# One block in place of two, with the modulation rows, the gates and the last keys' parts moved

**Profile.** The page is one execution under the profiler, slowest core; times in us unless marked ns, Lnnn a source line. Parts: engine busy times, 40 slices in busy tenths (PEclk is TensorE's granted clock), DMA queues, the critical chain, the costliest instruction groups (busy, mean ns, idle before and its releaser), DMA issues.

```text
span 551.8 us, 18998 instructions; the slowest of 8 cores (547.9 to 551.8 us)
## 1 busy us (share of the span) xinstructions
PE 507.0 (92%) x7842; PEld 215.4 (39%) x7842; DVE 466.5 (85%) x1356; ACT 361.2 (65%) x738; POOL 220.9 (40%) x440
## 2 busy tenths in 40 slices
PE   2799789899999999999999999999999986799995
PEld 2566442233333333333333333333333332355553
DVE  6757758899999999999999999999999237999983
ACT  6298300588888888887878888888888893122220
POOL 4135303523476677566775722332242332221000
PEclk9899965699999999999999999999999997899997
DMA  8833686205144342451532324524420000000000
GB/s 228 277 115 129 171 171 126 56 17 135 56 114 116 87 115 77 111 132 45 114 129 75 115 78 101 141 51 113 130 71 18 2 2 0 0 10 20 10 21 19
DMA packets 22615, 48.27 MB, mean 87 GB/s; under 512 B 4736, under 2 KB 14208, under 8 KB 22528
## 3 DMA queue, kind: packets, MB, share of 16 engines
q1 hardware_dynamic: 20480, 46.90, 31.8%
q0 software_dynamic: 2048, 0.15, 0.3%
HBM read 40.92 MB, written 5.96 MB: 85 GB/s over the span
## 4 chain that ended last, share of the span: by engine, by line
PE 72%; DVE 15%; ACT 4%; DMA 3%; POOL 3%; issue 2%; SPq 0%; DVEq 0%; POOLq 0%; ACTq 0%
PE p_acc L706 21%; PE p_log L694 14%; PE p_log L685 13%; PE p_max L676 9%; PE p_log L720 3%; PE pqk L465 2%; PE p_acc L832 2%; PE p_max L825 2%; DMA k_scr<-part 2%; DVE f_raw L1055 2%; DVE f_raw L1062 1%; DVE f_raw L1064 1%; PE p_log L729 1%; DVE f_raw L1049 1%; DVE f_raw L1060 1%
## 5 line engine op out<-in xcount | busy, mean ns | idle before, releaser
L968 DVE CUSTOM_DVE_ANT_0 part_out<-p_max,sum_tab 128x512 bf16<-128x512 f32 x512 | 323.5, 687 | 26.0 <-PE p_max L676 25.7
L893 ACT ACTIVATE probs<-p_log 128x512 f32<-128x512 f32 x512 | 265.3, 603 | 66.0 <-PE p_log L694 65.5
L676 PE MATMUL p_max<-k_st,q_st 48*32 48x512 f16 x2048 | 188.6, 399 | 3.6 <-DMA q_st<-q_scr 1.8
L685 PE MATMUL p_log<-q_st,k_st 50*32 50x512 f16 x2048 | 161.1, 384 | 0.0
L694 PE MATMUL p_log<-bias_win,pick 64*32 64x512 f16 x2048 | 160.4, 381 | 0.6 <-issue 0.6
L706 PE MATMUL p_acc<-probs,v_st 128*17 128x512 f32 x1024 | 135.9, 601 | 0.2 <-ACT probs L893 0.2
L685 PEld LDWEIGHTS p_log<-q_st,k_st 50*32 50x32 f16 x2048 | 44.1, 91 | 120.2 <-ACT probs L893 107.2
L676 PEld LDWEIGHTS p_max<-k_st,q_st 48*32 48x32 f16 x2048 | 51.5, 91 | 61.5 <-DVE part_max L968 42.1
L1111 POOL DMA_DIRECT2D q_st<-shiftT x64 | 37.0, 578 | 74.4 <-ACT shiftT L883 74.1
L694 PEld LDWEIGHTS p_log<-bias_win,pick 64*32 64x32 f16 x2048 | 52.0, 93 | 21.7 <-issue 2.1
L825 PE MATMUL p_max<-wguT,qT 128*128 128x512 f32 (+1 forms) x96 | 42.1, 591 | 2.3 <-DVE f_raw L1085 1.9
(11 more groups left out here) (118 smaller groups left out, 552.4 us busy)
## 6 DMA issues: line engine op xcount, KB each, us to landing
bias_win<-g_scr SPq DMA_DIRECT2D x64, 190.0 KB, 3.2
sum_tab<-g_scr SPq DMA_DIRECT2D x16, 736.0 KB, 5.5
k_st<-k_scr SPq DMA_DIRECT2D x32, 192.0 KB, 4.3
k_scr<-part SPq DMA_DIRECT2D x8, 384.0 KB, 3.1
q_st<-q_scr SPq DMA_DIRECT2D x32, 96.0 KB, 3.8
X<-in_x SPq DMA_DIRECT2D x4, 512.0 KB, 11.7
q_scr<-part SPq DMA_DIRECT2D x4, 384.0 KB, 3.1
f_raw<-in_w_gu SPq DMA_DIRECT2D x1, 1408.0 KB, 16.1
```

Source lines behind the costliest of these rows:

```text
L676: last = nc.tensor.matmul(p_max[lo:lo + COLS, max_slot(s, x), :], q_st[side:side + STACK, b, at + lo:at + lo + COLS], k_st[side:side + STA ...
L685: nc.tensor.matmul(p_log[lo:lo + COLS, bank_of(i, POS_LOG[kt]), :], k_st[side:side + rows, stack(i), kt * P + lo:kt * P + lo + COLS], q_st ...
L893: nc.scalar.activation(probs[:, kt, :], p_log[:, bank_of(i, POS_LOG[kt]), :], ACT.Exp).then_inc(s_prob, 1)
L968: nc.vector.tensor_tensor_reduce(out=part_out[:, max_slot(s, x), :], in0=p_max[:, max_slot(s, x), :], in1=sum_tab[:, buf(s), at:at + CH], ...
```

**Starting point.**

| | before |
|---|---|
| median of three runs | 554.01 us |
| profiled execution, its own time | 553.69 us |
| its span | 551.8 us |
| TensorE busy | 507.0 us (92%) |
| VectorE busy | 466.5 us (85%) |
| granted TensorE clock, 0 to 57 us | 0.97 |
| granted clock, 57 to 72.6 us | 0.89 |
| granted clock, 72.6 to 88 us, and 88 to 97 us | 0.56, 0.50 |
| granted clock, 120 to 400 us | 1.00 |
| DMA engines' busy share, 72.6 to 88 us | 0.93 |
| the four products with the modulation weights | at 73.87, 77.41, 81.38 and 85.35 us; 1.64, 2.07, 2.08 and 2.08 us |
| the six instructions of `gates` | 93.44 to 102.21 us |

**Task.**

```python
mod = (_silu(L0_c) @ L0_wmod).reshape(L0_c.shape[0], 6, 1, -1)
sa, ca, ga, sb, cb, gb = (mod[:, 0], mod[:, 1], mod[:, 2], mod[:, 3], mod[:, 4], mod[:, 5])
ga = (2 * (ga >= 0) - 1) * jnp.maximum(jnp.abs(ga), 0.25)
gb = (2 * (gb >= 0) - 1) * jnp.maximum(jnp.abs(gb), 0.25)
h = _layernorm(x, axis=-1) * (1 + ca) + sa
x = x + ga * attn(h)        # w_in gives k, v, q; 16 heads of 16; softmax(q k / 4 + bias(i - j)) v
h = _layernorm(x, axis=-1) * (1 + cb) + sb
x = x + gb * ffn(h)         # fp4 in blocks of 16: w_down(silu(w_gate h) * (w_up h))
```

**Modification.** Both stages stand in one block: each engine goes on to its second stage at its own pace, with waits on semaphores where memory is used again. The last chunk's keys are written into the queries' slots of `part`. The four modulation products follow the last values, write `pqk`, and end before the first `max_part`. The gates follow `store_shift(1)` in step 0.

```diff
+            slot_of = lambda g, m: m - FC if g == NCK - 1 else m
...
                         sp.dma_start(scr[f * P:(f + 1) * P, :, at * CH:(at + 1) * CH],
-                                         part[:, m, :, :]).then_inc(s_part[m], 16)
+                                     part[:, slot_of(g, m), :, :]).then_inc(s_part[m], 16)
...
+                            if g == NCK - 1:
+                                act.wait_ge(s_part[m - FC], 16 * NC)
+                            else:
                                 after(act, s_part[m], 16 * g)
...
+                pe.wait_ge(s_rest, first_unit[NCK])
+                pe.wait_ge(s_rep, 1)
+                pe.wait_ge(s_wmod25, 16)
+                for row, piece in ((GA, 2), (GB, 5), (SB, 3), (CB, 4)):
+                    for f in range(FC):
+                        last = nc.tensor.matmul(pqk[row // 2][:, row % 2 * D:(row % 2 + 1) * D], c_rep[:, f, :],
+                                                wmod_sb[:, f, piece * D:(piece + 1) * D],
+                                                start=(f == 0), stop=(f == FC - 1))
+                last.then_inc(s_rowp, 1)
...
             with nc.Block() as block:
                 @block.sync
                 def _(sp):
+                    first_sync(sp)
+
...
                     load_stacks(sp, 1)
                     load_max_table(sp, 1)
+                    sp.wait_ge(s_v, NCK)
+                    sp.wait_ge(s_gpart, 1)
+                    sp.wait_ge(s_rowp, 1)
                     for at in range(0, P, COLS):
                         load_bias(0, at)
...
                 @block.tensor
                 def _(pe):
+                    first_tensor(pe)
+
...
                     for s in range(LEAD):
                         for x in range(ITEMS):
-                            if s == 0 and x % TPC == TPC - 1:
-                                mod_rows(x // TPC)
                             if s == 1 and x == FIRST_SHIFT:
...
                     act.wait_ge(s_rowp, 1)
-                    nc.scalar.copy(mod_row.rearrange("p r d -> p (r d)"),
-                                   p_log[:, 0:2, :].rearrange("p b c -> p (b c)")).then_inc(s_rowc, 1)
+                    for v in range(2):
+                        last = nc.scalar.copy(mod_row[:, 2 * v:2 * v + 2, :].rearrange("p r d -> p (r d)"), pqk[v][:, :])
+                    last.then_inc(s_rowc, 1)
...
+                    dve.wait_ge(s_vst, NCK)
                     nc.vector.memset(p_acc[:, :], 0.0).then_inc(s_setup, 1)
...
                     row_shift(0)
                     store_shift(0)
-                    gates()
                     row_shift(1)
                     for i in range(STEPS):
                         if 1 <= i < STEPS - 1:
                             row_shift(i + 1)
                         if i < STEPS - 1:
                             store_shift(i + 1)
+                        if i == 0:
+                            gates()
                         if i >= OUT_LAG + 1:
                             finish(i - OUT_LAG - 1)
```

More of the change, by code:

```diff
@@ new lines, in first_gpsimd @@
+            def first_gpsimd(pool):
+                nc.gpsimd.memset(k_st[:, :, :], SHIFT_SCALE).then_inc(s_scale, 1)
+                nc.gpsimd.memset(v_st[:, :, :, HD:HD + 1], 1.0)
+                for g in range(NCK):
+                    for j, m in enumerate(chunk_units[g]):
+                        n = first_unit[g] + j
+                        pool.wait_ge(s_hi, n + 1)
+                        nc.gpsimd.tensor_single_scalar(part[:, slot_of(g, m), SMALL(m), :], part[:, slot_of(g, m), 0, :], 1.0 / QK_SCALE,
+                                                       ALU.mult).then_inc(s_lo, 1)
@@ new lines, in first_scalar, with root, bumps, modulate @@
+            def first_scalar(act):
+                act.wait_ge(s_small, 16)
+                nc.scalar.activation(c_act[:], c_raw, ACT.Silu).then_inc(s_silu, 1)
+                for k in range(KD, KG):
+                    nc.scalar.activation(bump[:, k, :], rel, ACT.Square, bias=offs[:, k:k + 1],
+                                         scale=-1.0).then_inc(s_sqa, 1)
+                def root(n):
+                    act.wait_ge(s_var, n + 1)
+                    t0, t1 = (g * TPC for g in ln_groups[n])
+                    nc.scalar.activation(ln_tmp[:, 1, t0:t1], ln_tmp[:, 4, t0:t1], ACT.Sqrt).then_inc(s_sqrt, 1)
+                def bumps(k0, k1):
+                    for k in range(k0, k1):
+                        if k == 0:
+                            act.wait_ge(s_neg, 1)
+                            act.wait_ge(s_sqk, 1)
+                        if k >= KD:
+                            act.wait_ge(s_sqa, k - KD + 1)
+                        nc.scalar.activation(bump[:, k, :], bump[:, k, :], ACT.Exp,
+                                             scale=nsh[:, k:k + 1]).then_inc(s_gexp, 1)
+                def modulate(g):
+                    act.wait_ge(s_tp, g + 1)
+                    act.wait_ge(s_col, 1)
+                    after(act, s_v, g - 1)
+                    lo = 0 if g < NC else 1
+                    for f in range(FC):
+                        last = nc.scalar.activation(hT[:, g % 2, f, lo:2, :].rearrange("p r c -> p (r c)"),
+                                                    pT[f][:, lo:2, :].rearrange("p r c -> p (r c)"), ACT.Identity,
+                                                    bias=mod_col[:, 0, f:f + 1], scale=mod_col[:, 1, f:f + 1])
+                    last.then_inc(s_hT, 1)
+                def keep_values(g):
+                    act.wait_ge(s_v, g + 1)
+                    t0 = (NCK - 1 - g) * TPC
+                    nc.scalar.copy(v_st[:, :, t0:t0 + TPC, 0:HD].rearrange("p h t d -> p t h d"),
+                                   pv.rearrange("p t (h d) -> p t h d", d=HD)).then_inc(s_vst, 1)
+                root(0)
+                root(1)
+                modulate(0)
+                root(2)
+                for g in range(NCK):
+                    units = chunk_units[g]
+                    for j in range(len(units) + 1):
+                        n = first_unit[g] + j
+                        if j == len(units) // 2 and g + 1 < NCK:
+                            modulate(g + 1)
+                        if j < len(units):
+                            m = units[j]
+                            if g == NCK - 1:
+                                act.wait_ge(s_part[m - FC], 16 * NC)
+                            else:
+                                after(act, s_part[m], 16 * g)
+                            act.wait_ge(s_qk, n + 1)
+                            nc.scalar.mul(part[:, slot_of(g, m), 0, :], pqk[n % 2][:, :], gain(m)).then_inc(s_hi, 1)
+                        if j > 0:
+                            m = units[j - 1]
+                            act.wait_ge(s_rest, n)
+                            nc.scalar.mul(part[:, slot_of(g, m), LOW(m), :], rest[:, m, :], QK_SCALE).then_inc(s_mid, 1)
+                            if n - 1 in table_units:
+                                bumps(*table_part(n - 1))
+                    for v in values_of[g]:
+                        keep_values(v)
@@ new lines, in first_vector, with statistics @@
+            def first_vector(dve):
+                link = chain(dve, s_chain1)
+                dve.wait_ge(s_small, 16)
+                link(nc.vector.tensor_single_scalar(nsh[:], sharp, -1.0, ALU.mult))
+                nc.vector.tensor_tensor(nsh[:], sharp, nsh[:], ALU.min).then_inc(s_neg, 1)
+                link(nc.vector.tensor_tensor(bump[:, 0:KD, :], offs[:, 0:KD].unsqueeze(2).broadcast_to((P, KD, GW)),
+                                             rel.unsqueeze(1).broadcast_to((P, KD, GW)), ALU.subtract))
+                nc.vector.tensor_tensor(bump[:, 0:KD, :], bump[:, 0:KD, :], bump[:, 0:KD, :], ALU.mult).then_inc(s_sqk, 1)
+                dve.wait_ge(s_silu, 1)
+                nc.vector.tensor_copy(c_rep[:], c_act[:].unsqueeze(2).broadcast_to((P, FC, P))).then_inc(s_rep, 1)
+                def statistics(n):
+                    g0, g1 = ln_groups[n]
+                    for g in range(g0, g1):
+                        dve.wait_ge(s_x[g], 16)
@@ L426, in _, with table_sum @@
-                @block.tensor
-                def _(pe):
-                    def transposes(g):
-                        pe.wait_ge(s_hn, g + 1)
-                        after(pe, s_hT, g)
+                            last = nc.vector.bn_stats(ln_stat[:, t, :], X[:, t, :])
+                        last.then_inc(s_bn, 1)
+                    dve.wait_ge(s_bn, g1)
+                    ln_statistics(dve, link, g0 * TPC, g1 * TPC, s_var, s_sqrt, n + 1)
+                def table_sum(k0, k1):
+                    for k in range(k0, k1):
+                        dve.wait_ge(s_gexp, k + 1)
+                        if k == 0:
+                            link(nc.vector.tensor_single_scalar(gval[:], bump[:, k, :], amps[:, k:k + 1], ALU.mult))
+                        else:
```

(119 more changed lines are left out.)

258 lines of the change are left out of this document (50 added, 208 removed).

**Effect.** The edit cost 1.1% of the run time.

The changed kernel took 560.26 us (median of four runs, 559.76 to 560.73) against 553.99 us before (552.84 to 564.46). The ratio is 1.011, with a 95% interval of 1.008 to 1.0139: it is slower by about 1%, where 546.5 us and a range of 542.5 to 550 had been forecast.

The account below looks back on a forecast made before the run. TensorE, busy at full clock from about 120 us, was taken as the bound, so only earlier first logits and fewer early stalls count: 0 + 6 + 2 - 0.5 = 7.5 us off 554.0 gives 546.5 us, range 542.5 to 550.

Parts of the forecast that it names:

- the 7.5 us of the forecast: Predicted total gain off 554.0 us: 0 for the first item, 6 for step 0's items, 2 less 0.5 for gates.
- From about 120 us on TensorE is at full clock, and nothing changes.: Rest of the kernel: TensorE busy without gaps at full clock, unchanged, so the change acts only between 57 and 104 us.
- The forecast of the slower side (556 us): Value and modulation products at low clock, first item at 77 us giving back 4 of 6 us, shift rows held 6 us.
- Last keys 4 to 5 us earlier.: Without ScalarE's 4.83 us store wait, last parts, stores and first stacks come sooner; stack load ends near 69, not 73.19 us.
- First item at 73 us, TensorE last.: Start of step 0's items: after values and modulation products, at 71 to 77 us, likeliest 73; no gain against 73.33 us.
- Items of step 0, 6 us.: Without a product among them, four items take 2.45 instead of 3.97 us; four times 1.5 us gives 6, the main term.
- Gates, 2 us less 0.5.: Gates moved behind step 0's store: TensorE's idle of 1.6 to 2.3 us goes, 2 us; 0.5 taken back for thin margin.

**Why the prediction was wrong.**

**The main cause.** The changed kernel measured 560.26 us because on one to three pairs of neighbouring cores (0 and 1, 2 and 3, and so on; a fallen pair, below) the granted TensorE clock fell to 0.81 at about 68 us, among the modulation products, and was back at 1.00 only from about 228 us. From the first to the last copy of the finished sums, an instruction that stands once in each step, a core of a fallen pair took 347.9 us and one that kept 1.00 took 334.5 us in the same execution, and their spans were 558.1 and 542.6 us. TensorE counts as busy for all of the time from 120 to 220 us on both cores, so its busy share does not show the loss; its matmuls do, 1889 against 2092 in these 100 us. That is 10% fewer at a clock that is 19% lower. Where no pair fell, the same kernel took 547.1 to 547.7 us, against 553.3 to 554.0 us for the kernel before on the same chip, a ratio of 0.9885 (0.987 to 0.990). Without the fall some 6 us are saved, near the 7.5 us of the forecast; the fall takes 12 to 13 us. One trace holds it; the other executions of this kernel with a fallen pair have no trace, but all except one show the same mean clocks on it (0.91 to 0.93) and the same time (558.7 to 560.7 us).

**What of the change brings the fall is only partly shown.** The fall is more frequent in the changed kernel (13 of 17 executions against 6 of 34 before; 7 of 11 against 3 of 20 on the two chips that ran both), and it begins about 1 us into the modulation products, which follow the last values at full clock with hardly a break. With those products back among the items it came in 3 of 10 executions, with the late keys in 1 of 5, with a pause of 1.35 us between values and products in 4 of 11, with zeroed rows in 2 of 8, with value products in their place in 2 of 4. Each count is lower and none is zero, but they are small, and the changed kernel itself went from 6 of 6 to 2 of 5 between series. Only two of these kernels ran beside it on the same chips: the one with the pause (4 of 11 against 7 of 11) and, in half of its executions, the one with zeroed rows (none of 4 against 2 of 5). That the dense piece of TensorE work is what brings it is argued from these counts, and not shown. The kernel before falls too, now and then, so it isn't the change's alone, and what starts the fall stays open.

The Trainium skill, page "TensorE: Matmul & The Clock Gate", Part 1, tells of a peak-current limiter that takes a die to 13/16 of the clock once a third core of it starts dense matmuls, and holds it while the load lasts. The level, 0.81, agrees with the trace. The rest fits less: here pairs fell and not dies (cores 6 and 7 fell while 4 and 5 of the same die kept 1.00), and the clock came back at about 228 us while TensorE was busy for 20.00 of 20 us.

**"From about 120 us on TensorE is at full clock, and nothing changes."** This is the step that failed. The prediction read that stretch of the kernel before, at 1.00 throughout, took its clock as given and put its cost at nothing. In the changed kernel it was 0.81 there up to 228 us on six cores, which cost 13.4 us between the first and the last copy of sums. The forecast of the slower side (556 us) had another mechanism: it feared the values and products at 0.50, with a first item at 77 us, and shift rows held up by 6 us. The values ran at 1.00 on all eight cores, the products at 1.00 or, once the clock had fallen, at 0.81, and the first item came at 70.8 to 72.6 us; the shift rows were held up by 3.2 us.

**Last keys 4 to 5 us earlier.** The wait went, but little of it reached the load. On core 6, the slowest before, ScalarE wrote its first part of the last keys at 56.96 instead of 62.23 us. The parts after it need VectorE, which was busy with a piece of the feed-forward weights:

```profile
56.96 0.58 ACT L330 ACTIVATE part<-pqk 128x512 f16<-128x512 f32 x1
...
58.42 1.25 DVE L383 TENSOR_REDUCE f_max<-f_raw 128x66 f32<-128x1056 f32 x1
...
60.56 1.29 DVE L418 SCALAR_TENSOR_TENSOR rest<-pqk,part 128x512 f32<-128x512 f32 x2
...
61.29 1.23 ACT L334 ACTIVATE part<-rest 128x512 f16<-128x512 f32 x2 [2.10 <-DVE rest L418]
```

So the store landed at 65.1 us instead of 67.2, and the load of the stacks behind it was issued 2.2 us earlier but took 6.07 instead of 4.59 us. It ended at 72.5 instead of 73.2 us, where 69 us had been forecast: 0.7 us sooner instead of 4.

**First item at 73 us, TensorE last.** Wrong in what comes last: the products ended at 70.2 to 71.6 us, and the stack load was last on seven of the eight cores. The gain was about 1 us instead of 0: the latest first item of any core came at 72.6 us, and at 72.3 us where no pair fell, against 73.5 us before. The early keys had their worth elsewhere. With the keys' wait put back and the products still behind the values, the values started at 67.00 us on the slowest core, took 5.97 us, most of them at 0.50, and the first item came at 76.35 us. That kernel took 551.2 to 552.1 us. So the early keys were worth 3.5 to 5 us, not by an earlier stack load but by getting TensorE through values and products early and at 1.00.

**Items of step 0, 6 us.** Right in mechanism, a little large. From the first item on VectorE to the first of the next step it was 14.75 us and is now 9.8 us, so 5.0 us were gained. Of the four products the first had cost VectorE only 0.4 us, since items were still in flight; the other three cost 1.5 us each.

**Gates, 2 us less 0.5.** Wrong: nothing was gained, and TensorE's idle time to be gained had been 1.61 us, not 2 (2.33 us was that of its weight load). On a core at 1.00 the gates ended at 105.93 us, while the maxima for the next shift rows had been ready at 102.83, and TensorE idled 2.41 us there instead of 1.61 us a step earlier. The store of shift rows ahead of the gates ended at 97.1 us, and the next maxima were there 5.7 us later, while the gates take 8.8 us: where the prediction saw a microsecond to spare, 3.2 us were wanting. The new stall also had a price of its own. In each of the two traces of this kernel without a fallen pair, six of the eight cores fell to 0.50 behind it for 3 to 4 us (one of eight before). In one of them these six took 334.9 to 336.2 us from the first to the last copy of sums, and the two that stayed at 1.00 took 334.5 us.

**The sum** of 7.5 us compares with 6.0 to 6.6 us where the clock stayed (medians of 553.65 and 553.66 us before, 547.06 to 547.66 us after): 1 for the first item, 5 for the items, nothing for the gates. That it comes so near is in part luck, as 0, 6 and 1.5 had been put there. The forecast of 546.5 us is near the kernel as it ran in 4 of 17 executions, at 547.1 to 547.7 us.

**What to carry to other kernels.**

When a change packs TensorE's work more densely on all cores at once, look at the granted clock of every core in every execution, ahead of the time: one pair that fell to 0.81 for some 160 us cost more here (12 us) than all that the change had saved (6 us). A median of a few runs on one chip can then have either sign (1.011 in one series, 0.9885 in another), so count the executions in which the clock fell, and repeat on another chip.

Work that moves into a gap is worth the gap only if what opens it stays open: with the products' move undone the rest gave 0.1%, with the early keys undone 0.4%, and all together 1.15%, each where no pair fell. And a serial chain of small instructions on a helper engine (the gates, 8.8 us) has to be set against the next moment at which that engine is wanted, at the pace that the changed kernel will have there; TensorE's idle time in that place can cost some of the clock behind it as well.

**What the hardware showed beyond expectation.**

- A third clock level, 0.81, beside 0.50 and 1.00. It lasted some 160 us in the one trace that holds it (from 67 to 69 us to 226 to 229 us on six cores), outlived 20 to 24 us of 0.50 in between, and ended while TensorE was busy without a break.
- It takes neighbouring cores in pairs. In the changed kernel's first series 14 of 24 pairs fell, and in none of 89 executions of all kernels did a core fall alone.
- Executions at 596 to 608 us occurred as well, in the kernel before (596.4, 607.34 and 607.93 us) and in the changed one (601.31 us), each with mean clocks of 0.79 to 0.87 on both pairs of one die (cores 0 to 3 or 4 to 7). No trace of them was taken, so where they lose it is open.
